# A Mamba and mixture-of-experts block: the state sum moves from channels on partitions to tokens on partitions

### Which function is being tuned?

```python
xn = layernorm(x)
# Mamba
x_ssm, x_gate = split(xn @ W_in + b_in)
x_conv = silu(causal_conv4(x_ssm) + conv_b)
Bm, Cm = split(x_conv @ W_bc + b_bc)
dt = softplus(x_conv @ W_dt + b_dt); A = -exp(A_log)
h = h * exp(dt[:, :, None] * A) + (dt * x_conv)[:, :, None] * Bm[:, None, :]    # over time
y = einsum('bdn,bn->bd', h, Cm) + x_conv * D
m = layernorm(y * silu(x_gate) @ W_out + b_out + xn)
# experts: top 2 of 8 by softmax(xn @ gate_w)
h1 = gelu(layernorm(xn @ w1 + b1)); y2 = h1 @ w2 + b2
f = layernorm(combine(y2) + xn)
out = x + m + f
```

### What was edited?

The sum in `psY` is kept with tokens on partitions. `add_up` no longer multiplies by the identity (identity stationary, four matmuls of 512 columns): it transposes each 128x128 block of the products and lets PSUM add it, 16 fp32 transposes with the block as the stationary operand. `seed` and the gate projection are turned the same way (the activations become stationary), and the gate's bias becomes a row added to all partitions. The gated result now has tokens on partitions, so `transpose_gated` turns it back in turn 0, ScalarE copies it to SBUF, and `project_out` moves to turn 1, before the copy-out, `seed` and that turn's `add_up`. The gating moves ahead of the second product in turn 0, the copy-out behind the first product in turn 1.

```diff
             def add_up(u, before):
                 pe.wait_ge(S["hC_done"], 2 * u + 2)
                 for k in range(2):
                     for hd in range(KD):
-                        m = nc.tensor.matmul(psY[:, hd * CHUNK:(hd + 1) * CHUNK], ident[:, :], h_sb[:, 2 * before + k, hd],
-                                             start=False, stop=True, skip_group_check=True)
+                        for q in range(TPC):
+                            m = nc.tensor.matmul(psY[:, q * DIM + hd * P:q * DIM + (hd + 1) * P],
+                                                 h_sb[:, 2 * before + k, hd, q * P:(q + 1) * P], ident[:, :],
+                                                 is_transpose=True, start=False, stop=True, skip_group_check=True)
                 m.then_inc(S["sum_done"], 1)
-            def seed():
+            def seed(c):
+                if c is not None:
+                    pe.wait_ge(S["mo_copied"], c + 1)
+                for q in range(TPC):
+                    for hd in range(KD):
+                        m = nc.tensor.matmul(psY[:, q * DIM + hd * P:q * DIM + (hd + 1) * P], x_conv[:, hd, q * P:(q + 1) * P],
+                                             diagD[:, hd, :], start=(q * DIM % CHUNK == 0 and hd == 0), stop=True,
+                                             skip_group_check=True)
+                m.then_inc(S["seed_done"], 1)
+            def transpose_gated(c):
+                pe.wait_ge(S["y_gated"], c + 1)
                 for hd in range(KD):
-                    m = nc.tensor.matmul(psY[:, hd * CHUNK:(hd + 1) * CHUNK], diagD[:, hd, :], x_conv[:, hd], start=True, stop=True)
-                m.then_inc(S["seed_done"], 1)
+                    for q in range(TPC):
+                        m = nc.tensor.transpose(psY[:, hd * CHUNK + q * P:hd * CHUNK + (q + 1) * P],
+                                                gated[:, q, hd * P:(hd + 1) * P], ident[:, :])
+                m.then_inc(S["gT_ready"], 1)
...
                 elif name[:4] == "gate":
-                    project(psB[:, :], [W_in_sb[:, k, DIM + hd * P:DIM + (hd + 1) * P] for k in range(KD)], xT_in, "gate_ready")
+                    for half in range(2):
+                        q = hd * 2 + half
+                        for k in range(KD):
+                            m = nc.tensor.matmul(psB[:, half * DIM:(half + 1) * DIM], xT_in[:, k, q * P:(q + 1) * P],
+                                                 W_in_sb[:, k, DIM:2 * DIM], start=(k == 0), stop=(k == KD - 1))
+                    m.then_inc(S["gate_ready"], 1)
...
             def project_out(c):
-                pe.wait_ge(S["y_gated"], c + 1)
+                pe.wait_ge(S["gT_copied"], c + 1)
...
                         transpose_h(u)
+                        if pr == 1:
+                            project_out(c)
                         spread_C(s + 1, pr * 2 + 1, 1, half, g)
                         pe.wait_ge(S["y_copied"], u + 1)
                         transpose_x(u + 1)
-                        if pr == 1:
-                            pe.wait_ge(S["mo_copied"], c + 1)
-                            seed()
-                        add_up(u, 1 - pr % 2)
+                        if pr != 1:
+                            add_up(u, 1 - pr % 2)
                         spread_C(s + 2, state[0], 0, par, g)
                         if TASKS[pr] is not None:
                             wait_taken(TASKS[pr - 1] if pr else "gate1", g if pr else c)
                             task(TASKS[pr], g)
                         if pr == 0:
-                            project_out(c)
+                            transpose_gated(c)
+                        if pr == 1:
+                            seed(c)
+                            add_up(u, 1 - pr % 2)
                         up(u + 1, e_up)
...
# ScalarE, after gelu of turn 0
+            def copy_gated(c):
+                act.wait_ge(S["gT_ready"], c + 1)
+                nc.scalar.activation(gated_T[:, :, :], psY[:, :].rearrange("p (k t) -> p k t", k=KD), ACT.Copy
+                                     ).then_inc(S["gT_copied"], 1)
...
# VectorE
-                    V.tensor_scalar(gate_silu[par][:, hd], psB[:, :], b_in_sb[:, KD + hd:KD + hd + 1], None, ALU.add
+                    V.tensor_tensor(gate_silu[par][:, 2 * hd:2 * hd + 2, :], psB[:, :].rearrange("p (q d) -> p q d", q=2),
+                                    b_gate_rep[:, :].rearrange("p (q d) -> p q d", q=1).to_broadcast([P, 2, DIM]), ALU.add
...
                             hidden_stats(u)
+                            times_C(u, pr * 2, 0, half)
+                            if pr == 0:
+                                gate(c, ahead)
                             if pr == 1:
                                 copy_mo(c)
-                            times_C(u, pr * 2, 0, half)
...
                             times_C(u, pr * 2 + 1, 1, half)
-                            if pr == 0:
-                                gate(c, ahead)
                             hidden_norm(u)
```

More of the change, by code:

```diff
@@ L166, in build_program @@
         dtx = scan_area.take(KD, CHUNK)
-        gate_silu = [scan_area.take(KD, CHUNK)]
+        gate_silu = [scan_area.take(TPC, DIM)]
         dt_sb = [scan_area.take(KD, CHUNK)]
         FIRST = -(-scan_area.at // DIM)
-        gate_silu.append(scan_area.take(KD, CHUNK))
+        gate_silu.append(scan_area.take(TPC, DIM))
         dt_sb.append(scan_area.take(KD, CHUNK))
@@ L178, in build_program @@
         mid = scan_more.take(KD, CHUNK)
-        gated = scan_more.take(KD, CHUNK)
+        gated = scan_more.take(TPC, DIM)
         bc_f = scan_more.take(CHUNK)[0:PARTS * BC, :]
@@ L184, in build_program @@
         mo_stage = sb("mo_stage", [P, KD * CHUNK])
+        gated_T = sb("gated_T", [P, KD, CHUNK])
+        b_gate_rep = sb("b_gate_rep", [P, DIM])
         end_area = Carve(area, TILES * DIM)
@@ L241, in build_program @@
             bc_taken dt_ready bcp_ready soft_taken soft_exp soft_ready dtx_ready seed_done B_stored B_loaded0 B_loaded1 repC_ready
-            exp_done dbx_done scan_done hC_done sum_done y_gated out_ready mo_copied mo_stored
+            exp_done dbx_done scan_done hC_done sum_done y_gated gT_ready gT_copied out_ready mo_copied mo_stored
             xin_loaded xin_T xT_copied h_ready bn_done var_ready ve_h rstd_ready norm_done hT_done gelu_done
@@ L261, in build_program @@
             (b_out_rep[:, :], everywhere(b_out)),
+            (b_gate_rep[:, :], everywhere(b_in[DIM:2 * DIM])),
         ]
@@ L673, in _ @@
                         gelu(u, e)
+                        if pr == 0:
+                            copy_gated(c)
                         if pr == CONV_TURN:
@@ L678, in _ @@
                             gate_silu_of(c, half)
+            copy_gated(CHUNKS)
             with act.Fori(MAMBA_TURNS, FFN_TURNS) as u:
@@ L862, in project_out @@
             def project_out(c):
-                pe.wait_ge(S["y_gated"], c + 1)
+                pe.wait_ge(S["gT_copied"], c + 1)
                 for q in range(TPC):
                     for k in range(KD):
-                        m = nc.tensor.matmul(psY[:, q * DIM:(q + 1) * DIM], gated[:, k, q * P:(q + 1) * P], W_out_sb[:, k, :],
+                        m = nc.tensor.matmul(psY[:, q * DIM:(q + 1) * DIM], gated_T[:, k, q * P:(q + 1) * P], W_out_sb[:, k, :],
                                              start=(k == 0), stop=(k == KD - 1))
@@ L880, in _ @@
             pe.wait_ge(S["tables_ready"], 1)
-            seed()
+            seed(None)
             spread_C(0, 0, 0, 0, 0)
@@ L911, in _ @@
                         if pr == 0:
-                            project_out(c)
+                            transpose_gated(c)
+                        if pr == 1:
+                            seed(c)
+                            add_up(u, 1 - pr % 2)
                         up(u + 1, e_up)
             add_up(MAMBA_TURNS, 1)
+            transpose_gated(CHUNKS)
             project_out(CHUNKS)
@@ L1163, in gate @@
                 dve.wait_ge(S["gate_done"], c + 1)
-                V.tensor_tensor(gated, psY[:, :].rearrange("p (a t) -> p a t", a=KD), gate_silu[par], ALU.mult
+                V.tensor_tensor(gated, psY[:, :].rearrange("p (q d) -> p q d", q=TPC), gate_silu[par], ALU.mult
                                 ).then_inc(S["y_gated"], 1)
```

### What does the profiler show before the change?

How to read it: one execution, slowest core, us unless ns; L and a number is a source line. 1 busy time by engine, 2 the same in 40 slices (tenths; PEclk the granted TensorE clock), 3 DMA queues, 4 the chain that set the end, 5 groups by cost and what they waited for, 6 DMA issues and landing times. The chain is left out here.

```text
span 2195.8 us, 27505 instructions
## 1 busy us (share of the span) xinstructions
PE 1641.8 (75%) x5288; PEld 862.6 (39%) x5289; DVE 1865.2 (85%) x2815; ACT 1308.4 (60%) x2119; POOL 1067.7 (49%) x885
## 2 busy tenths in 40 slices
PE   4334489999999999999999999999999999500000
PEld 4333144544544454444445444444445445200000
DVE  6444689989999898989999898988989894289999
ACT  3222167767676776667676767767676674334333
POOL 3555544444444444444344434444444442378775
PEclk9999799999999999999999999999999999755555
DMA  6832422222222222222221222222222221344443
GB/s 210 271 119 108 170 91 78 73 78 72 77 82 81 71 72 85 73 72 77 78 82 67 86 73 72 81 78 79 70 83 77 70 79 60 98 133 144 148 154 123
DMA packets 144220, 213.93 MB, mean 97 GB/s; under 512 B 26470, under 2 KB 112358, under 8 KB 144121
## 3 DMA queue, kind: packets, MB, share of 16 engines
q1 hardware_dynamic: 126988, 170.96, 23.6%
q0 software_dynamic: 12288, 33.57, 4.6%
q10 hardware_dynamic: 4848, 8.56, 1.0%
HBM read 148.21 MB, written 64.82 MB: 97 GB/s over the span
## 5 line engine op out<-in xcount | busy, mean ns | idle before, releaser
L481 POOL TENSOR_TENSOR area<-area,more 128x1024 f32<-128x1024 f32 x258 | 608.1, 2357 | 700.7 <-DVE area L1059 699.4
L593 ACT ACTIVATE area<-area,A_sb 128x512 f32<-128x512 f32 x516 | 343.7, 714 | 272.4 <-DVE area L1059 272.1
L824 PE MATMUL psY<-area,ident 128*128 128x512 f32 x1032 | 492.6, 623 | 0.0
L1059 DVE TENSOR_TENSOR_SCAN area<-area 128x512 f32<-128x512 f32 x256 | 325.7, 1332 | 45.2 <-POOL area L481 23.7
L1059 DVE TENSOR_TENSOR_SCAN area<-area,h_last 128x512 f32<-128x512 f32 x256 | 345.3, 1408 | 14.0 <-PE psY L824 13.8
L1075 DVE TENSOR_TENSOR area<-area,psC 128x1024 f32<-128x1024 f32 x256 | 308.4, 1205 | 15.6 <-DVE hstats L1080 13.5
L797 PE MATMUL psH<-w_sb,ffn_xT 128*128 x556 | 267.7, 604 | 36.8 <-DVE h_norm L1089 34.7
L824 PEld LDWEIGHTS psY<-area,ident 128*128 128x128 f32 x1032 | 198.1, 201 | 210.8 <-issue 210.8
L807 PE MATMUL psX<-w_sb,h_T 128*128 x1024 | 255.2, 392 | 1.5 <-issue 1.5
L615 ACT ACTIVATE h_T<-psT,be_T,g_T 128x128 f32<-128x128 f32 x552 | 207.5, 456 | 6.3 <-issue 4.6
L807 PEld LDWEIGHTS psX<-w_sb,h_T 128*128 128x128 f32 x1024 | 184.0, 189 | 50.8 <-issue 31.0
(11 more groups left out here) (176 smaller groups left out, 2395.8 us busy)
## 6 DMA issues: line engine op xcount, KB each, us to landing
more<-B_rows_d SPq DMA_DIRECT2D x130, 512.0 KB, 3.7
xin<-sorted_x SPq DMA_DIRECT2D x140, 128.0 KB, 2.0
sorted_y<-y_out SPq DMA_DIRECT2D x138, 128.0 KB, 1.9
area<-xnT_d SPq DMA_DIRECT2D x18, 512.0 KB
mamba_d<-mo_stage SPq DMA_DIRECT2D x17, 512.0 KB, 2.8
area<-L_attn_x SPq DMA_DIRECT2D x8, 1024.0 KB
xnT_d<-w_sb ACTq DMA_DIRECT2D x16, 512.0 KB
w_sb<-L_ffn_w SPq DMA_DIRECT2D x16, 512.0 KB
```

The costliest lines, as they stand in the source:

```text
L481: pool.tensor_tensor(inflow[:, k], dtx, B_rep[par][:, k].rearrange("p (a t) -> p a t", a=1).to_broadcast([P, KD, CHUNK]), ALU.mult).then_i ...
L593: e = nc.scalar.activation(decay[:, k, hd], dt_sb[par][:, hd], ACT.Exp, scale=A_sb[:, hd, n:n + 1])
L824: m = nc.tensor.matmul(psY[:, hd * CHUNK:(hd + 1) * CHUNK], ident[:, :], h_sb[:, 2 * before + k, hd], start=False, stop=True, skip_group_c ...
L1059: a = V.tensor_tensor_scan(h_sb[:, buf, hd], decay[:, k, hd], inflow[:, k, hd], start, ALU.mult, ALU.add)
```

### How long did it take before?

| what | value |
|---|---|
| median of 3 | 2198.66 us (2194.37 to 2201.97) |
| profiled execution | 2197.59 us, span 2195.8 us |
| TensorE (PE) busy | 1641.8 us, 75% |
| VectorE (DVE) busy | 1865.2 us, 85% |
| ScalarE (ACT) busy | 1308.4 us, 60% |
| GpSimd (POOL) busy | 1067.7 us, 49% |
| mean granted TensorE clock | 0.909 |

### What was expected?

VectorE was taken to set the main loop's pace, TensorE's saving counting only where VectorE waits. 3 us a chunk less 0.7 left 2.3 us over 16 chunks, about 38 us: 2160 us, range 2135 to 2190.

### Faster or slower?

The edit cost 2.5% of the run time.

The changed kernel takes 2252.35 us (median of 8 runs, 2249.75 to 2254.87), the kernel before 2198.73 us beside it. The ratio is 1.0248, 95% interval 1.0234 to 1.0262: slower by 54 us.

What follows compares the result with a forecast made beforehand.

Steps and rivals of the forecast that it cites:

- the extra transposes and the ScalarE copy fit into idle time: Main loop: the added transposes on TensorE and the copy on ScalarE were to cost no time.
- forecast rate of the transposes: TensorE's sum: 16 accumulating transposes at about 1.9 us a turn, in place of 3.60 us for the identity sum.
- the fall of the waits: VectorE's scans wait 1.8 us a chunk for the sum, mostly to go; of 1.9 us for the softplus, 1.2 go.
- a gain of 3 us a chunk: Main loop: VectorE's shorter waits for the sum and the softplus together counted as 3 us saved a chunk.
- 0.7 us a chunk of new waits in turn 1: Turn 1: projection, copy-out, seed and sum before the next scan were to give back 0.7 us a chunk.
- The seed, counted as 16 passes: Turn 1 on TensorE: 16 passes with weight loads of 190 ns each, about 3.2 us where it was 1.8.
- The way named to the other side: Transposes at 0.226 us a pass relieve nothing, turn 1 stalls the scan 2.5 us a chunk: 2239 us; slower given 0.08.

### Why was the prediction wrong?

The prediction was faster by 38 us, 2160 us, with a range of 2135 to 2190 us; the kernel took 54 us more, 2252.35 us.

**The main cause is one that the prediction did not look for: the length of TensorE's loop body.** One matmul of 512 columns became four transposes of 128, and the seed, the gate projection and the turning back added more short ones, so a pass of the loop grew from some 1,526 to 1,894 instructions (counted in the built programs, an fp32 matmul as two loads and two passes, a transpose as one of each). At each of the 7 jumps back TensorE then stood idle for some 4.8 us, where it had 0.2 us before. At the jump that was read closely it ran its next matmuls at a granted clock of 0.50 (the 1.2 GHz level, 3.77 us for 1.99). The instruction queue moved 79 packets and 1.29 MB in place of 7 and 0.11, some ten packets in every pass, where the kernel before moved none after its first pass. With the same work in a loop of one chunk, half as long, the queue moved 0.08 MB, the idle time fell from 33.6 to 5.5 us, and the kernel took 2212.31 us: 40 of the 54 us. The step that failed is "the extra transposes and the ScalarE copy fit into idle time": it put the new instructions at nothing, having counted their microseconds and not their number.

The Trainium skill, Runtime: NRT & Kernel Launch, section Instruction fetch mechanics, says that an engine's instruction buffer, 128 KiB for TensorE, is refilled in 16 KiB blocks, and that a taken branch whose target isn't in the current 2-page window forces a fetch before execution can continue. The trace agrees in the size of a block: the 72 more packets carry 1.18 MB, 16 kB each. By that page's 2,048 instructions in 128 KiB the two bodies are an estimated 95 and 118 KiB, so by its rule both jumps should force a fetch. The trace agrees for the longer body only; the shorter one jumps back with 0.2 us idle and no packet on the queue. That the longer body is fetched anew though it is estimated below 128 KiB is not explained by any run here.

**The forecast rate of the transposes was right**: about 1.9 us for 16, measured 1.91 us. So was the fall of the waits: VectorE's wait for the sum ahead of its scans went, and its wait for the softplus fell from 26.3 to 9.3 us.

**The step that counted these two falls as a gain of 3 us a chunk, 48 us in all, failed too: it took a wait for lost time.** The kernel before with half of its sum, which frees TensorE as much as the transposes do and changes nothing else, gained 15.8 us, 1.0 us a chunk. VectorE's waits had let GpSimd's product finish alone. A group of four scans took 4.92 us after a wait of 1.15 us, and 6.16 us without one, with GpSimd's product running beside it. The scans grew by 3 to 5% in the mean (1407 to 1471 ns and 1332 to 1377 ns), an estimated 1.7 us over the 32 scans of a chunk. The Trainium skill, SBUF — State Buffer, section Who interferes with whom, says that a VectorE instruction with two SBUF inputs contends with a GpSimd instruction that reads SBUF. The trace agrees: the same VectorE product with two SBUF inputs took 1.23 us alone and 1.63 us beside GpSimd.

**The 0.7 us a chunk of new waits in turn 1 were mis-sized: the runs show some 1.6.** The prediction named the output projection, the copy-out behind it, the seed and the sum. The projection is what was late: with the loop shortened to one chunk and the gating at its old place, VectorE waits 1.5 us for it before the copy-out, and leaving out half of the projection saved 28.7 us (2206.69 to 2177.99 us), 1.8 us a chunk. The seed, counted as 16 passes and about 3.2 us in all (16 loads of 190 ns are 3.0 us), took 1.95 us. With the gating early, as the change has it, the projection's wait is only 0.4 us, but the scans of turn 1 run beside GpSimd's product (5.9 us where they took 4.8), and turn 1 is as long.

**The way named to the other side, transposes as slow as 0.226 us a pass, did not happen.** Its 2239 us lay on the right side for the wrong reason; only its second half, a longer chain in turn 1, came about, at 1.6 us a chunk in place of 2.5.

Added up from the runs, the relief of TensorE alone gives 15.8 us. The longer way through turn 1 takes 25 us (2206.69 us with the short loop and the gating at its old place, beside 2181.25 us for the kernel before with half of its sum). The early gating takes 5.6 us (2212.31 beside 2206.69 us), and the refetched body 40 us (2252.35 beside 2212.31 us). That makes an estimated 55 us slower, measured 54. The shares depend on the order: with the gating at its old place the refetched body takes 23 us (2230.14 beside 2206.69 us).

### What carries over to other kernels?

A change that trades long instructions for more short ones must be counted in instructions of the loop body too: look at the instruction queue's bytes and at idle time without a reason at the first instruction of the loop; a loop over half as much work per pass brought back 40 us here. A wait of an engine is worth its length only if nothing else gets out of the way meanwhile: compare how long the work behind it takes with and without the wait. When a step moves to a later turn, look for who waits at its end.

### What did the runs show that was not expected?

- A jump back in TensorE's loop is nearly free (0.2 us idle) with a body of some 1,526 instructions, and costs some 4.8 us with 1,894, and then over 5 us at a granted clock of 0.50 at the jump that was read; where between them it turns was not measured.
- Transposes with the data as the stationary operand add into PSUM in fp32 at 1.91 us for 16 blocks of 128x128, against 3.60 us for the identity matmuls of the same data.
- The seed's 16 loads and passes of 128 columns take 1.95 us, 0.12 us each, though a load is recorded with 190 ns in the mean: the recorded length of a load is not the distance to the next.
- With less work on TensorE the mean granted clock of the whole run fell: 0.909 in the kernel before, 0.892 with half of its sum alone, 0.894 in the changed kernel with the short loop. The kernel with half of the sum was faster all the same.
- Moving one operation of VectorE can lengthen another. The gating reads one operand from PSUM and took 1.21 us beside GpSimd's product; once it had moved ahead, the scans came to stand there. First the kernel before, then the changed one, timelines of turn 0 into turn 1:

```profile
1066.18 2.35 POOL L481 TENSOR_TENSOR area<-area,more 128x1024 f32<-128x1024 f32 x1
1066.35 1.21 DVE L1164 TENSOR_TENSOR more<-psY,area 128x1024 f32<-128x1024 f32 x1
...
1068.20 4.77 DVE L1059 TENSOR_TENSOR_SCAN area<-area 128x512 f32<-128x512 f32 x4
```

```profile
1097.17 2.35 POOL L484 TENSOR_TENSOR area<-area,more 128x1024 f32<-128x1024 f32 x1
...
1098.05 5.89 DVE L1095 TENSOR_TENSOR_SCAN area<-area 128x512 f32<-128x512 f32 x4
```
